# Moving normaliser columns between ScalarE and GpSimd in the first layer of a two-layer convolution kernel

### What does this kernel compute?

```python
# layer 0, one image per core
h = relu(einsum('bchw,co->bohw', x, w1) + b1)
ks = relu(einsum('bohw,o->bhw', h, w2[:, 0]) + b2[0]) * 20.0 + 1.0
sigma = ks / 3.0
logits = -gauss_kernel / (2.0 * sigma[..., None, None] ** 2)   # 9x9 taps, one set for each pixel
wgt = exp(logits)
wgt = wgt / sum(wgt, axis=(-2, -1), keepdims=True)             # the normaliser: a sum of 81 exps a pixel
low_freq = sum over 81 taps of shifted x * wgt
enhanced = x + low_freq
x = (enhanced - mean) / sqrt(var + 1e-5)
# layer 1: per-pixel and per-channel 3x3 filters, leaky relu, a 3x3 convolution, + x
```

### What was edited?

`VA` falls from 12 to 5 and `VP` from 10 to 9, so `NP` goes from (32 - 12) / 10 = 2 groups to (32 - 5) / 9 = 3. GpSimd makes the arguments of units 3 and 7, and no longer that of unit 1. The three groups are tied to the units 0, 1 and 3: products at u on GpSimd, exps at u + 1 on ScalarE, sums at u + 2 on VectorE. Before, both products came at u = 2, the exps at 3 and 4, the sums at 4 and 5.

```diff
-VA = 12
-VP = 10
+VA = 5
+VP = 9
 NP = (NV - VA) // VP
...
-POOL_UNITS = (1, 3, 7)
+POOL_UNITS = (3, 7)
+TAP_UNITS = (0, 1, 3)
...
                     if g + 4 < UNITS and on_pool(g + 4):
                         keep_a(g + 4)
-                    if 3 <= u < 3 + NP and not is_last(n):
-                        tap_weights(n + 1, u - 3)
+                    if u - 1 in TAP_UNITS and not is_last(n):
+                        tap_weights(n + 1, TAP_UNITS.index(u - 1))
                     if u < SUM_SLOTS and not is_last(n):
                         weight_sums(n + 1, u * VA // SUM_SLOTS, (u + 1) * VA // SUM_SLOTS)
...
-                    if 4 <= u < 4 + NP and more:
-                        tap_sum(n + 1, u - 4)
+                    if u - 2 in TAP_UNITS and more:
+                        tap_sum(n + 1, TAP_UNITS.index(u - 2))
...
-                    if u == 2 and not is_last(n):
-                        for k in range(NP):
-                            tap_argument(n + 1, k)
+                    if u in TAP_UNITS and not is_last(n):
+                        tap_argument(n + 1, TAP_UNITS.index(u))
```

### What does the profiler show before the change?

One profiled execution on the slowest core, in us unless ns is written; L12 is line 12 of the kernel. 1 busy time (PEld: TensorE's weight loads), 2 busy tenths in 40 slices (PEclk: granted clock), 3 DMA queues, 4 the chain that ended last, 5 costly groups with the idle time before them and its releaser, 6 DMA issues.

```text
span 883.1 us, 18173 instructions; the slowest of 8 cores (874.8 to 883.1 us)
## 1 busy us (share of the span) xinstructions
PE 772.5 (87%) x7106; PEld 364.0 (41%) x7106; DVE 688.7 (78%) x790; ACT 455.4 (52%) x985; POOL 696.4 (79%) x450
## 2 busy tenths in 40 slices
PE   5788888898988873779999999999998999999986
PEld 2576766676766762212232223222222322222222
DVE  0677777676777776788999989998997999989951
ACT  2999999999999983224232322233232233213110
POOL 2277888877888873498888899898978889898990
PEclk9799999999999996558999999999998999999988
DMA  9633443333332113342766767576766657676641
GB/s 223 187 101 108 118 139 111 111 99 98 111 112 61 53 39 80 75 93 51 150 137 144 144 129 156 122 157 130 150 138 127 134 121 154 133 149 137 139 101 48
DMA packets 46398, 105.31 MB, mean 119 GB/s; under 512 B 5885, under 2 KB 22654, under 8 KB 44394
## 3 DMA queue, kind: packets, MB, share of 16 engines
q1 hardware_dynamic: 36522, 69.87, 30.3%
q0 software_dynamic: 9504, 34.08, 21.4%
q10 hardware_dynamic: 288, 0.21, 0.1%
HBM read 36.24 MB, written 16.78 MB: 60 GB/s over the span
## 4 chain that ended last, share of the span: by engine, by line
PE 26%; POOL 24%; ACT 20%; DMA 12%; DVE 10%; issue 9%; SPq 0%; POOLq 0%; DVEq 0%; ACTq 0%
PE bank L540 13%; POOL work L1246 13%; DMA work<-work 10%; PE bank L524 6%; ACT work L686 6%; ACT work L660 5%; POOL work L1239 4%; POOL work L1189 4%; DVE work L1017 3%; ACT work L667 2%; PE bank L455 2%; ACT work L625 2%; DMA image<-in_x 2%; ACT work L673 2%; DVE work L903 1%
## 5 line engine op out<-in xcount | busy, mean ns | idle before, releaser
L1017 DVE TENSOR_TENSOR work<-bank,image 128x1024 f32<-128x1024 f32 (+1 forms) x264 | 311.5, 1202 | 49.0 <-PE bank L524 33.8
L540 PE MATMUL bank<-image,l1c 64*64 64x512 f32 x2304 | 295.2, 616 | 5.5 <-DVE work L1031 5.5
L1246 POOL TENSOR_TENSOR work<-work 128x1024 f32<-128x1024 f32 (+1 forms) x99 | 258.8, 2614 | 5.0
L524 PE MATMUL bank<-work,sel_sf 108*128 108x512 bf16 x585 | 176.7, 407 | 25.9 <-ACT work L763 16.0
L1239 POOL TENSOR_TENSOR work<-work 128x1024 f32<-128x1024 f32 (+1 forms) x66 | 157.5, 2386 | 43.9 <-DMA work<-work 39.5
L455 PE MATMUL bank<-work 128*64 128x128 f32 (+1 forms) x2304 | 151.8, 281 | 16.6 <-ACT work L686 16.6
L776 ACT ACTIVATE image<-work 128x1024 f32<-128x1024 f32 x31 | 32.8, 1059 | 246.7 <-POOL work L1246 246.7
L455 PEld LDWEIGHTS bank<-work 128*64 128x64 f32 x2304 | 129.2, 147 | 49.8 <-ACT work L686 31.7
L686 ACT ACTIVATE work<-work 128x1024 f32<-128x1024 f32 x128 | 134.6, 1051 | 12.3 <-POOL work L1189 6.4
L524 PEld LDWEIGHTS bank<-work,sel_sf 108*128 108x128 bf16 x585 | 41.8, 99 | 209.8 <-issue 66.2
L540 PEld LDWEIGHTS bank<-image,l1c 64*64 64x64 f32 x2304 | 71.3, 134 | 136.1 <-issue 120.3
(11 more groups left out here) (114 smaller groups left out, 785.7 us busy)
## 6 DMA issues: line engine op xcount, KB each, us to landing
work<-work POOLq DMA_DIRECT2D x64, 512.0 KB, 6.6
work<-image SPq DMA_DIRECT2D x128, 128.0 KB, 5.5
out<-work SPq DMA_DIRECT2D x64, 256.0 KB, 3.3
image<-in_x SPq DMA_DIRECT2D x14, 1024.0 KB, 6.0
work<-in_xt SPq DMA_DIRECT2D x51, 256.0 KB, 3.5
work<-in_xt SPq DMA_DIRECT2D x17, 288.0 KB, 3.9
image<-in_x SPq DMA_DIRECT2D x4, 256.0 KB, 6.2
work<-in_x SPq DMA_DIRECT2D x1, 1024.0 KB, 5.6
```

The source lines that it names most:

```text
L524: mm = pe.matmul(spread_ps[u % 2][:, 512 * k:512 * k + 512], sel_sf_sb[:, t, :], sf_st[:, i % 2, 512 * k:512 * k + 512], start=True, stop= ...
L540: mm = pe.matmul(conv_ps[C * h:C * h + C, s, :], wconv_sb[C * s:C * s + C, t, :], E[C * s:C * s + C, r0:r0 + 2, dx:dx + W], start=(t == 0) ...
L1017: dve.tensor_tensor(dst.rearrange("p (r w) -> p r w", w=W), spread.rearrange("p (r w) -> p r w", w=W), E[:, r0:r0 + rows_of(i), dx:dx + W] ...
L1246: pool.tensor_tensor(a, a, prod[POOL_TAPS[k]][:, 0:n], ALU.add).then_inc(pool_done, 1)
```

### What were the times without the change?

| what | value |
| --- | --- |
| time, median of 3 runs | 884.37 us (883.46 to 888.8) |
| the profiled execution | 884.88 us, span of its slowest core 883.1 us |
| busy share of the span | PE 87%, DVE 78%, ACT 52%, POOL 79% |
| granted TensorE clock, mean of the cores | 0.927 to 0.937 |
| one argument on VectorE (L894), 128 x 1024 | 1210 ns |
| one sum of a group on VectorE (L873), 128 x 810 | 993 ns |
| one enhance on GpSimd (L1200), 128 x 512 | 1277 ns |

### What did the forecast say?

ScalarE, busy 19.59 of 20 us, was taken to set the pace. Its 2.4 us saved a band, less waits of up to 0.7 and perhaps 0.4 us, left 1.2 us x 15 bands = 18 us off 884.4: 866 us, range 856 to 878.

### Faster or slower?

Change in run time: +5.2%.

The changed kernel took 932.24 us (median of 4 runs, 929.37 to 951.02), the kernel before 886.59 us beside it: a ratio of 1.0517, with a 95% interval of 1.0454 to 1.0579. It is slower by 46 us.

The account below looks back on a forecast made before the run.

Parts of the forecast that it names:

- Its sums of work: Work per first-layer band: ScalarE down 2.4 to about 16.7 us, GpSimd 15.9 to 14.6, VectorE 14.3 to 16.2, TensorE 17.3.
- The two waits that it named: ScalarE waiting for GpSimd: unit 3's exponential up to 0.7 us more, the first group's exp perhaps 0.4 us more.
- the 2.4 us saved on ScalarE: Per band on ScalarE: seven running-sum exps give back 2.4 us, one copy 0.58, three larger group exps cost 0.6 more.
- TensorE stays at 17.3 us: TensorE's work in a first-layer band stays at 17.3 us, which makes it the fullest engine after the change.
- its 1.2 us: One argument added to VectorE's work in each band, 1.21 us, beside about 0.7 us of sums.
- 18.2 us a band: Expected first-layer band length after the change, 1.2 us shorter in each of 15 bands.
- The other side that it named: Both waits exceed 2.4 us a band through unit 7's late argument and VectorE's late blur: 0.3 us more a band, 889 us.

### Why was the prediction wrong?

The forecast was 866 us from 884, with 4 chances in 5 for faster; measured were 932.24 us, 5.2% slower than before.

**What it had right.** Its sums of work held, the first roughly. ScalarE's work was to fall by 2.4 us a band, to 16.7; measured were 17.14 us, about 1.8 less than before, so this term was a quarter too large. GpSimd was put at 14.6 us (measured 14.63), VectorE at 16.2 (15.44). The two waits that it named came in about its sizes: the exponential of unit 3 waits 1.14 us for GpSimd's argument in place of 0.33, and the first group's exp 0.26 us for its product.

**The step that failed.** The forecast counted only waits of ScalarE for GpSimd, 1.2 us a band, and held that the rest of the 2.4 us saved on ScalarE would come through, with "TensorE stays at 17.3 us". A band of the changed kernel lasts 22.5 us on average, while its fullest engine, TensorE, is busy for 18.5 us in three typical bands. What sets it, by the code and the waits in the trace, is a ring: VectorE's argument needs a free band buffer, so it waits for TensorE's blur; the blur needs ScalarE's exponential, and that the argument. ScalarE had been in that ring and full; less work on it leaves every delay elsewhere in the ring as it is. The change made three such delays, and the forecast's sum priced none of them:

- **The clock, the main cause.** TensorE's short waits, 1.3 and 1.4 us close together, are followed by 3.5 to 7 us at 1.2 GHz in nearly every band, where the kernel before had 3.5 us or none. With the second of these waits filled with 17 spare matmuls the clock stayed full in all bands but the first and the last, and the kernel took 897.29 us in place of 932.24: the falls of the clock cost the changed kernel 35 us. The kernel before loses by its own falls at most 0.4 us a band, 6 us in all. This is an estimate: in three of its bands, 57.98 us, ScalarE is busy for 56.74 us, and ScalarE's work does not shrink with a fuller clock (in the changed kernel it is 17.1 us a band at a mean clock of 0.85 as at 1.00). So 29 to 35 of the 46 us lost are the clock. "TensorE stays at 17.3 us" was wrong by this alone; TensorE's busy time is 19.0 us in a band with 6.6 us of half clock, and 15.9 us in one with none.
- **The places of the products.** GpSimd's subtraction of 0.24 us, which TensorE's transpose needs, came to stand behind a product of 1.42 us, which opened the 1.3 us wait. With only this subtraction put ahead of the product the changed kernel took 916.34 us; with only the early places given to the groups of the kernel before, that kernel took 926.06 us. The forecast followed the products' exps to ScalarE, and never asked what else GpSimd's queue held at units 1 and 2.
- **The argument of unit 1 on VectorE.** The forecast added its 1.2 us to VectorE's work and gave it no wait in the sum. But VectorE's arguments come in a row after a blur, and ScalarE waits for each, while GpSimd stands idle for up to 7 us. With only this put back the changed kernel took 911.85 us; with only this done to the kernel before, 907.72.

These three aren't independent, and their sizes don't add: the two edits act in part by the clock. With the clock held at full speed the changed kernel's band is still 20.40 us, against 19.33 us on average before: ScalarE works for 17.1 us of it and waits for 3.3, about 1.4 of them for VectorE's arguments and 1.2 for GpSimd's. So the forecast, with 18.2 us a band, would have missed without the clock too: 897.29 us is 1.1% over the kernel before.

**The other side that it named** was this mechanism's first half: waits over 2.4 us a band, by GpSimd's late argument and VectorE's added work, to 889 us. It was too small because it had no term for the clock, though the trace before showed the clock falling: a mean of 0.91 in two bands of three.

**What the columns alone are worth.** With 27 columns in three groups, but the argument of unit 1 on GpSimd and no product ahead of the small subtraction, the kernel ran at 0.9932 of the time before (0.9901 to 0.9963), some 6 us. So even there little came through: ScalarE's work was 1.7 us a band less, but its waits for arguments of GpSimd and VectorE grew by 1.2 us. No engine is full there (over two bands, 37.68 us, the busiest is ScalarE with 34.4), and every second band still has a stretch of half clock.

The Trainium skill, "TensorE: Matmul & The Clock Gate", section "HAM oscillation — how this bites in real kernels", tells of a kernel in which waits for DMA between groups of matmuls throttle TensorE again and again, so that the change of the clock is paid many times over. The trace agrees in this: the clock fell once in nearly every band, and the same four matmuls took 1.98 us in place of 1.05. The waits here were for other engines, and none was over 1.4 us.

### What carries over to other kernels?

When an engine is full, relieving it is worth only what the ring of waits around it leaves; look for what the helper's queue already holds, and put the short piece that another engine waits for ahead of the long one. TensorE's short waits have a second price, the clock behind them: read the granted clock band by band. Price it by averages over a whole repeat of the pattern, and not by two neighbouring bands, since where a band is cut shifts with the delays: in the kernel before the band at full clock lasted 18.59 us, less than ScalarE's average work of 18.9 us a band. Spare matmuls in such a wait are a cheap test of how much the clock costs (here 35 us in 932), and in a kernel that can't close the wait, perhaps a remedy; here the filled kernel was still 1.1% slower than the one before.

### What did the runs show of the hardware?

In the changed kernel the granted clock fell from its level of 1.00 to 0.50 (2.4 to 1.2 GHz) although no wait of TensorE in the band from 188.66 us was over 1.4 us. At half clock four f32 matmuls of 128x512 took 1.98 us and not 1.05. The changed kernel's bands came in steps: 20.41 us with no half clock (20.40 with 1.12 us of spare matmuls in one wait), 22.0 with 3.5 us of it and 23.5 with 6.6, the same work in each but for the spare matmuls; so each 3 to 3.5 us of half clock cost 1.5 to 1.6 us. In the kernel before, where ScalarE is busy for 56.74 of 57.98 us, falls of 3.5 us in two bands of three can have cost at most 0.4 us a band: in these two kernels the same kind of fall had very different prices.
